# A routed patch-convolution kernel: pixel order inside the patch rows, and the order of the last image's ranking

### Which function is being tuned?

```python
g = x.reshape(8, 32, 4, 96, 96)                        # group norm, 32 groups
v = ((g - mean(g, (2, 3, 4))) / sqrt(var(g, (2, 3, 4)) + 1e-5)).reshape(x.shape)
pooled = v.reshape(b, c, gh, p, gw, p).mean(axis=(3, 5))
r1 = silu(bn(conv2d(pooled, rw1), rg1, rb1))
scores = sigmoid(conv2d(r1, rw2) + rbias2).reshape(b, num_patches)
top_vals, top_idx = top_k(scores, 144)
sel = patches[top_idx].reshape(b * k, c, 4, 4)
y = pixel_unshuffle(sel, 2)                            # 4 x c channels of 2 x 2 positions
y = silu(bn(conv2d(y, ew1), eg1, eb1))
y = silu(bn(conv2d(y, dww, groups=64, pad=1), dwg, dwb))
y = bn(conv2d(y, ew2), eg2, eb2)
refined = pixel_shuffle(y, 2).reshape(b, k, c, p, p) * top_vals
out = x + scatter(refined, top_idx)
```

### Which lines change?

The order inside a patch row becomes (i, j, c, r): the four pixels of a quadrant lie side by side for each channel. Six places follow from it. The pooling reads runs of four neighbouring floats, and reduces over the quadrants and the four pixels (two axes instead of one). The sum of the squares' strips reads runs of 16 neighbours. The transposes of the selected rows (`turn`) read every fourth float of a row (16 bytes apart) instead of 128 neighbours; the row is the stationary operand there. The weights, scales and biases of the last convolution, and the host's packing and unpacking, are permuted to match. VectorE did all five blocks of the pooling before as well, and still does.

The second part is order. For the last image TensorE transposes the scores (`own_scores`) right behind the logits and the previous image's `find`, ahead of the network of tile 4; VectorE runs the last ranking ahead of the two additions (`refine`) of tile 4 and not behind them; and TensorE runs the last `find` ahead of the transposes of tile 5 and not behind them.

```diff
--- before.py
+++ after.py
@@ -371,13 +371,13 @@
                 block_in(dve, n, g)
                 if n and g == 0:
                     dve.wait_ge(turned_parts, n)
-                nc.vector.tensor_reduce(parts[0:p, g, :], block(n, g)[0:p, :].rearrange("p (s c) -> p c s", c=C),
-                                        AX.X, ALU.add).then_inc(part_ready, 1)
+                nc.vector.tensor_reduce(parts[0:p, g, :], block(n, g)[0:p, :].rearrange("p (q c r) -> p c q r", q=4, c=C),
+                                        AX.XY, ALU.add).then_inc(part_ready, 1)
 
             def group_squares(n):
                 dve.wait_ge(strip_ps, 2 * NRB * (n + 1))
-                nc.vector.tensor_reduce(strip_sum[:, :], strips[:, :].rearrange("p (x g k) -> p g x k", x=4, k=C // GROUPS),
-                                        AX.XY, ALU.add).then_inc(strips_read, 1)
+                nc.vector.tensor_reduce(strip_sum[:, :], strips[:, :].rearrange("p (g k) -> p g k", g=GROUPS), AX.X,
+                                        ALU.add).then_inc(strips_read, 1)
                 dve.wait_ge(strips_read, n + 1)
                 nc.vector.tensor_copy(group_sq[:, :].rearrange("p (g k) -> p g k", k=C // GROUPS),
                                       strip_sum[:, :].unsqueeze(2).broadcast_to([C, GROUPS, C // GROUPS])).then_inc(group_sq_ready, 1)
@@ -485,7 +485,7 @@
             for t in range(B + EXPERT + 2):
                 a, n, r, m = t, t + 1, t - RANKED, t - EXPERT
                 ranks = 0 <= r < B
-                if m > 0:
+                if m > 0 and r != B - 1:
                     refine(m - 1, 1)
                 if a < B:
                     group_squares(a)
@@ -528,13 +528,16 @@
                 if n < B:
                     pool_block(n, 0)
                     pool_block(n, 1)
+                if r == B - 1:
+                    refine(m - 1, 0)
+                    refine(m - 1, 1)
                 if ranks:
                     indices(r)
                 if n < B:
                     pool_block(n, 2)
                     pool_block(n, 3)
                     pool_block(n, 4)
-                if 0 <= m <= B:
+                if 0 <= m <= B and a != B - 1:
                     refine(m, 0)
 
         @program.tensor
@@ -611,10 +614,10 @@
                     pe.wait_ge(gathered[m], 16)
                 if m:
                     pe.wait_ge(refined, 2 * m - 1 + j)
-                v = sel[m % SELS][:, :].rearrange("s (i j r c) -> s i j r c", i=2, j=2, r=4)
+                v = sel[m % SELS][:, :].rearrange("s (i j c r) -> s i j c r", i=2, j=2, r=4)
                 for i in range(2):
                     for r in range(4):
-                        done = nc.tensor.transpose(pairs[:, j, i, TILE * r:TILE * r + TILE], v[:, i, j, r, :], s_at("ident"))
+                        done = nc.tensor.transpose(pairs[:, j, i, TILE * r:TILE * r + TILE], v[:, i, j, :, r], s_at("ident"))
                 done.then_inc(turned_ps, 1)
 
             def conv1(m):
@@ -660,13 +663,17 @@
                     strip_sums(n, 0)
                 if a < B:
                     router(a)
+                if r == B - 1:
+                    find(r)
                 if 0 <= m:
                     turn(m, 0)
                     turn(m, 1)
                 if a < B:
                     logits(a)
-                if 0 <= r < B:
+                if 0 <= r < B - 1:
                     find(r)
+                if a == B - 1:
+                    own_scores(a)
                 if n < B:
                     strip_sums(n, 1)
                 if m == 0:
@@ -682,7 +689,7 @@
                     strip_sums(n, 3)
                 if 0 <= m:
                     conv2(m, 0)
-                if a < B:
+                if a < B - 1:
                     own_scores(a)
                 if 0 <= m:
                     conv2(m, 1)
@@ -732,14 +739,14 @@
     put(small, S_AT["rw1"], np.tile(np.asarray(L0_conv_rw1).reshape(RH, C).T, (1, COPIES)))
     put(small, S_AT["rw2"], np.broadcast_to(np.tile(np.asarray(L0_conv_rw2).reshape(RH, 1), (COPIES, 1)), (C, C)))
 
-    w2 = np.asarray(L0_conv_ew2).reshape(C, 4, HID).transpose(2, 1, 0).reshape(HID, 4 * C)
+    w2 = np.asarray(L0_conv_ew2).reshape(C, 4, HID).transpose(2, 0, 1).reshape(HID, 4 * C)
     put(wide, W_AT["w2"], np.concatenate([w2, w2]))
-    put(wide, W_AT["s2"], np.broadcast_to(np.asarray(L0_conv_eg2).reshape(C, 4).T.reshape(1, 4 * C), (C, 4 * C)))
+    put(wide, W_AT["s2"], np.broadcast_to(np.asarray(L0_conv_eg2).reshape(1, 4 * C), (C, 4 * C)))
     for row in range(2):
-        wide[row:C:HID, W_AT["e2"]] = np.asarray(L0_conv_eb2).reshape(C, 4).T.reshape(1, 4 * C)
+        wide[row:C:HID, W_AT["e2"]] = np.asarray(L0_conv_eb2).reshape(1, 4 * C)
 
     x = np.asarray(x)
-    patches = x.reshape(B, C, GH, 2, 2, GH, 2, 2).transpose(0, 2, 5, 3, 6, 4, 7, 1)
+    patches = x.reshape(B, C, GH, 2, 2, GH, 2, 2).transpose(0, 2, 5, 3, 6, 1, 4, 7)
     heads = np.broadcast_to(x[:, 0:HEADS, 0, 0].reshape(1, B, HEADS), (C, B, HEADS))
     arrays = {"in_patches": np.ascontiguousarray(patches).reshape(B * NP, ROW), "in_heads": np.ascontiguousarray(heads),
               "in_small": small, "in_wide": wide}
@@ -748,5 +755,5 @@
     args.append(nc.dram_tensor("out_x", (B * NP, ROW), F32, kind="ExternalOutput").ap())
     build(nc, *args)
     r = run_bass_kernel_spmd(nc, [arrays], core_ids=[0])
-    y = r.results[0]["out_x"].reshape(B, GH, GH, 2, 2, 2, 2, C)
-    return np.ascontiguousarray(y.transpose(0, 7, 1, 3, 5, 2, 4, 6)).reshape(B, C, HW, HW)
+    y = r.results[0]["out_x"].reshape(B, GH, GH, 2, 2, C, 2, 2)
+    return np.ascontiguousarray(y.transpose(0, 5, 1, 3, 6, 2, 4, 7)).reshape(B, C, HW, HW)
```

### Where does the old version spend its time?

One profiled execution on the slowest core, in us unless ns is written; L12 is line 12 of the kernel. 1 busy time (PEld: TensorE's weight loads), 2 busy tenths in 40 slices (PEclk: granted clock), 3 DMA queues, 4 the chain that ended last, 5 costly groups with the idle time before them and its releaser, 6 DMA issues.

```text
span 324.2 us, 3188 instructions
## 1 busy us (share of the span) xinstructions
PE 231.0 (71%) x1156; PEld 113.6 (35%) x1156; DVE 235.5 (73%) x347; ACT 161.2 (50%) x197; POOL 68.1 (21%) x78
## 2 busy tenths in 40 slices
PE   0848573786777898589488939893869748876760
PEld 0104113222341454335142613352346445543430
DVE  4992997999799799879999998999870550303320
ACT  4745743555728476556945683677317311223310
POOL 0040000430151052005301520252035044101101
PEclk9985755559555557598958986797767955679996
DMA  7999920299789949953999699689319849833023
GB/s 277 339 411 349 402 94 0 97 346 405 304 294 385 419 195 344 413 248 159 319 403 394 267 338 392 292 334 279 148 39 369 254 193 316 347 136 129 18 113 129
DMA packets 13535, 86.67 MB, mean 267 GB/s; under 512 B 2768, under 2 KB 2896, under 8 KB 3152
## 3 DMA queue, kind: packets, MB, share of 16 engines
q0 software_dynamic: 7840, 47.19, 40.2%
q1 hardware_dynamic: 5680, 39.28, 30.6%
HBM read 48.71 MB, written 47.19 MB: 296 GB/s over the span
## 4 chain that ended last, share of the span: by engine, by line
PE 43%; DVE 30%; ACT 15%; issue 8%; DMA 2%; POOLq 0%; POOL 0%; SPq 0%; DVEq 0%; ACTq 0%
DVE parts L374 17%; PE strips L550 9%; DVE onehot L422 6%; PE finds L605 6%; ACT squares L291 5%; PE pairs L625 5%; PE pairs L646 5%; PE pairs L634 4%; PE pairs L617 3%; PE misc L559 3%; PE pairs L643 2%; PE misc L566 2%; DVE onehot L445 2%; ACT sel_t L317 2%; PE misc L585 2%
## 5 line engine op out<-in xcount | busy, mean ns | idle before, releaser
L374 DVE TENSOR_REDUCE parts<-x 128x128 f32<-128x2048 f32 (+1 forms) x40 | 145.0, 3675 | 3.1 <-DMA x<-in_patches 3.1
L291 ACT ACTIVATE squares<-x,neg_shift 128x1024 f32<-128x1024 f32 (+1 forms) x80 | 87.8, 1143 | 45.1 <-PE strips L550 40.9
L550 PE MATMUL strips<-squares,s_ones 128*32 128x512 f32 (+1 forms) x320 | 80.0, 832 | 16.6 <-ACT squares L291 16.6
L469 DVE SCALAR_TENSOR_TENSOR sel<-pairs,coef,sel 128x1024 f32<-128x1024 f32 x18 | 22.8, 1283 | 51.8 <-PE pairs L646 51.8
L266 POOL DMA_INDIRECT out_x<-x,keep x40 | 39.0, 976 | 40.8 <-DVE keep L433 31.1
L241 POOL TENSOR_TENSOR rstd<-var_eps,minus_half 128x1 f32<-128x1 f32 x8 | 8.0, 1006 | 132.0 <-DVE var_eps L399 132.0
L317 ACT ACTIVATE sel_t<-pairs,shift,rstd 128x1024 f32<-128x1024 f32 (+7 forms) x32 | 24.4, 831 | 19.3 <-PE pairs L617 19.1
L422 DVE SCALAR_TENSOR_TENSOR onehot<-score,small,order 128x576 uint8<-128x576 f32 (+1 forms) x40 | 31.6, 812 | 0.3
L634 PE MATMUL pairs<-h,taps 128*128 128x128 f32 x72 | 15.0, 373 | 22.4 <-ACT h L325 22.4
L550 PEld LDWEIGHTS strips<-squares,s_ones 128*32 128x32 f32 (+1 forms) x320 | 10.9, 123 | 52.5 <-ACT squares L291 38.1
L625 PE MATMUL pairs<-sel_t,small 128*64 128x256 f32 x144 | 24.2, 496 | 5.0 <-ACT sel_t L317 5.0
(11 more groups left out here) (71 smaller groups left out, 190.3 us busy)
## 6 DMA issues: line engine op xcount, KB each, us to landing
x<-in_patches SPq DMA_DIRECT2D x32, 1024.0 KB, 12.2
x<-in_patches SPq DMA_DIRECT2D x8, 512.0 KB, 9.0
sel<-in_wide SPq DMA_DIRECT2D x1, 768.0 KB, 17.6
small<-in_small SPq DMA_DIRECT2D x1, 656.0 KB, 14.4
out_x<-x,keep POOLq DMA_INDIRECT x40, 7.2
sel<-in_patches,index POOLq DMA_INDIRECT x9, 14.2
out_x<-sel,index POOLq DMA_INDIRECT x9, 12.5
heads<-in_heads SPq DMA_DIRECT2D x1, 64.0 KB, 1.8
```

Of the source, the lines that this page charges most:

```text
L291: nc.scalar.activation(squares[h % HALVES][0:p, :], block(n, g)[0:p, ROW // 2 * (h % 2):ROW // 2 * (h % 2) + ROW // 2], ACT.Square, bias=n ...
L374: nc.vector.tensor_reduce(parts[0:p, g, :], block(n, g)[0:p, :].rearrange("p (s c) -> p c s", c=C), AX.X, ALU.add).then_inc(part_ready, 1)
L469: nc.vector.scalar_tensor_tensor(out=v, in0=pairs[:, j], scalar=coef[:, m:m + 1], in1=v, op0=ALU.mult, op1=ALU.add).then_inc(refined, 1)
L550: done = nc.tensor.matmul(strips[32 * x:32 * x + 32, :], s_ones[0:p, :], squares[h % HALVES][0:p, 512 * y:512 * y + 512], start=g == 0, st ...
```

### How long did it take before?

| | before |
|---|---|
| time, median of three runs | 325.65 us |
| the profiled execution: its time / its span | 326.01 us / 324.2 us |
| busy: TensorE (PE) / its weight loads (PEld) / VectorE (DVE) / ScalarE (ACT) / GpSimd (POOL) | 231.0 / 113.6 / 235.5 / 161.2 / 68.1 us |
| VectorE pooling (L374), 40 instructions | 145.0 us, shortest 3578 ns, longest 3809 ns |
| TensorE waited for that pooling, at the transposes of L559 | 11.0 us in all, 3 times |
| the transposes of L559 begin at | 24.47, 52.31, 80.11, 108.31, 141.45, 171.78, 202.38, 233.14 us |
| ranking of the last image on VectorE | 257.58 to 263.9 us |
| first convolution of the four last tiles (L625) begins at | 268.66, 284.76, 297.66 us, and one more behind |
| mean granted TensorE clock | 0.739 of full speed |

### What happened to the run time?

Run time went down by 4.3%.

| | before | after |
|---|---|---|
| time, median (lowest to highest, 4 runs each) | 325.33 us (324.52 to 326.1) | 311.49 us (309.36 to 312.89) |
| ratio | | 0.9569, 95% interval 0.9507 to 0.9632 |
| the profiled execution: time / span | 326.01 / 324.2 us | 312.89 / 311.1 us |
| busy: PE / DVE / ACT | 231.0 / 235.5 / 161.2 us | 229.2 / 180.6 / 160.7 us |
| TensorE's matmuls waited for the pooling | 11.0 us, 3 times | 0 us |

The change made the kernel 13.8 us faster. VectorE gave up 54.9 us of work, four times as much.

What follows compares the result with a forecast made beforehand. It took TensorE's idle time for the pooling to bind three images, TensorE and ScalarE alternating to bind the later ones, and the late ranking to delay the tail: 325.65 - 11.0 - 4.5 + 1 = about 311 us, between 305 and 323.

Steps and rivals of the forecast that it cites:

- a shorter pooling: Pooling on VectorE: TensorE's idle time for it at three images would go, a gain capped at 11.0 us.
- an earlier last ranking: Tail: 6.3 us of ranking run beside tile 4's network, so find and next convolution start earlier, about 4.5 us gained.
- dearer transposes: Transposes of selected rows: strided weight loads, priced by no profile row, allowed 0.1 us for each of nine tiles, 1 us.
- put at nothing: From the fourth image on: TensorE and ScalarE alternating bind an iteration, so a shorter pooling gives nothing.
- The forecast of 2.2 to 2.7 us: One pooling of 2048 floats, read in runs of four, against 3677 ns before; VectorE gives up 40 to 58 us.
- the strips' matmuls and ScalarE's squares set the pace behind that idle time: First three images: these bind once TensorE's idle 4.05, 5.37 and 1.61 us are gone, capping the gain at 11.0 us.
- 4.05 us forecast: First image: TensorE's idle time for the pooling, taken as the most that could be gained there.
- 1.61 us forecast: Third image: TensorE's idle time for the pooling, taken as the most that could be gained there.
- the time of the next convolution: Tail: find starts near 257 us, transposes and normalising follow, the convolution starts near 264 instead of 268.66 us.
- forecast 0.9 us: Tail: the network of tile 4 is pushed back by about this much while TensorE awaits the scores.
- the rival: Strided weight loads slow by 0.75 ns a float, some 2 us a tile, 18 us, for 327 us; slower given 0.08.

### Why was the prediction right, and where it missed?

The forecast was 311 us, between 305 and 323, by a shorter pooling (11.0 us), an earlier last ranking (4.5 us) and dearer transposes (-1 us). Measured: 311.49 us, against 325.33. The total is right, and none of its three terms quite is: the first three images gave less than forecast, which two iterations behind them, put at nothing and 2.2 us shorter in the traces, in part made good; the tail gained by another way than forecast; and a tile's strided transposes cost twice what was allowed. That the sum came within 0.5 us is partly luck.

**The main cause is the pooling's reading pattern.** Reading runs of four neighbouring floats in place of single floats 512 bytes apart took one pooling of 2048 floats from 3677 to 2271 ns, 1.80 to 1.11 ns a float. With that pattern alone put back into the changed kernel, the time rose from 311.49 to 321.65 us, 10.2 of the 13.8 us. The forecast of 2.2 to 2.7 us came from another reduction in the profile, 512 floats in runs of four in 679 ns, and held. The two measured times agree with the Trainium skill, page "Advanced Engine Details and Errata", section "SBUF Cachelines", by which reads that fall in one 16-byte line go at full speed and reads that take a new line each time pay for it.

**Most of the gain in work was no gain in time.** That was forecast from one column: of 235.5 us of VectorE only the 11.0 us for which TensorE stood idle at the transposes of the pooled sums could come back. VectorE gave up 54.9 us and the kernel 13.8. From the fifth image on an iteration takes 30.3 to 30.8 us before and 30.4 to 30.8 after.

**The first three images gave 7.3 us, not 11.0.** The step "the strips' matmuls and ScalarE's squares set the pace behind that idle time" failed twice.
- First image: 4.05 us forecast. The transposes came 3.4 us sooner, but the mean behind them only 1.8 us (26.84 to 25.05 us), since ScalarE stood until 23.58 us for the last convolution's weights, ahead of the pooled sums in its order. With that wait moved behind them the mean began at 22.68 us and the second image's transposes 2.4 us sooner.
- Third image: 1.61 us forecast, none measured; the interval from the second to the third transposes was 27.80 us before and 27.84 after. Before, TensorE's granted clock was 0.92 from 72 to 80 us, while VectorE held it up anyway, and blocks of strips took 2.1 us; after, it was 0.50 from 44 to 96 us, the lower of the two levels (1.2 GHz), and the same blocks took 2.7 to 3.0 us. The last two blocks and the small matmuls between them were 1.7 us longer, about what the pooling gave back. Two more kernels with the slow pooling bear it out, the one before with only the order changed and the changed one with only the old pattern: there the clock was 0.50 from 72 to 80 us, TensorE did not wait for the pooling at the third transposes at all, and the interval was 27.84 us in both. With matmuls added in TensorE's idle places the clock over 24 to 100 us rose from 0.54 to 0.78, and this interval fell to 25.60 us.

So the 11.0 us were the idle time of one execution, and that of others was less. In those two kernels with the slow pooling TensorE waited 8.2 and 8.3 us, and by the fourth transposes the change had brought 8.2 us. Between the fourth and the fifth the interval was 33.1 us before and 31.8 after, but it was 31.9 and 32.0 us in the two kernels just named, so this 1.3 us is not shown to be the pooling's.

The eighth transposes came 9.4 us sooner in the traces, where two traces of the same work up to there differed by 1.2 us. The kernel with the new rows and the old order, 7.8 us faster than before, has them at the same 223.8 us. By medians the new rows are worth 7.8 us (alone, 324.62 to 316.83), and the pooling's pattern 10.2 us (put back, 321.65 against 311.49).

**The tail gave about its 4.5 us by another way.** The order alone, put into the kernel before, took it from 324.62 to 320.21 us, 4.4 us; in the whole change the tail lost 3.7 us. The step that failed is the time of the next convolution. It was forecast near 264 us of the old span, 30.9 us behind the last transposes of pooled sums; it began 36.6 us behind them, 1.1 us later than before. Part of it is the tile ahead, whose first convolution waits for the scores: forecast 0.9 us, measured 1.2 (14.1 to 15.3 us behind the transposes). The rest are three pieces which the forecast time leaves about as long as they mostly were at the full clock, and which ran at the lower level or near it: the network of the tile ahead (11.6 us from its first convolution to the find, where it was 9.1 us to the end of its last convolution), the last find (4.70 us, not 2.5), and the transposes (3.45 us, not 2.2). In four other kernels with the new order the find took 2.9 us and that convolution began 33.9 to 34.2 us behind the transposes, 1.3 to 1.7 us sooner than before; the network took its 11.6 us there too. Behind it the order turned out right: TensorE no longer stands 5.14 us for VectorE's ranking, the stretch after no longer runs wholly at the lower level, and the first convolution of the tile after that starts 48.0 us behind those transposes, not 51.7. Over eight kernels the find starts 26.8 to 27.0 us behind them with the new order (six kernels) and 30.9 with the old (two), and from them to the end it takes 85.3 to 87.4 us against 91.1 and 91.3.

**The strided transposes cost twice what was allowed a tile, and far less than the rival said.** The rival had loads slowed by 0.75 ns a float, 1.5 us a tile (and a time of 327 us, where its own terms, 325.65 - 11.0 - 4.5 + 18, give 328). VectorE's float cost 0.69 ns more when strided, and one load of TensorE did slow, from 142 to 212 ns, 0.55 ns a column. But loads run beside the matmul before them, and sixteen went from 1.95 to 2.16 us, 0.2 us a tile; 0.1 was allowed. The kernel whose transposes read neighbours again took 309.4 and 313.5 us, no faster than the one that has them strided.

What stays open: why the clock falls where it does, and whether that is what spreads the runs of the changed kernel over 3.5 us, where those of the kernel before lie within 1.6, 2.4 and 3.0 us in three sets. Open too is how much of the 2.4 us at the first image's weights would last to the end: the kernel without that wait took 308.8 to 313.1 us.

### What carries over to other kernels?

Price an engine's saving by the idle time that the engine behind it shows for it, and then ask what stands second in line at each of those places: another engine's wait in program order, or the clock. When a layout is chosen, look at which operand of which engine gets the long stride; a reduction of floats one by one at 512 bytes costs 1.6 times that in runs of four, while weight loads that run beside matmuls made sixteen transposes only a tenth longer. An idle time read from one execution can be larger in that one than in others: here 11.0 us in one and 8.2 and 8.3 us in two with the same pooling. Durations read at TensorE's full clock need not hold for a stretch whose idle gaps have been moved.

### What did the runs show of the hardware?

VectorE's reduction reads 2048 floats at 1.80 ns each when every one lies 512 bytes from the last, and at 1.11 ns in runs of four. TensorE's load of 128 columns of floats takes 142 ns from neighbours and 212 ns at 16 bytes apart, at the full clock; at the lower level a load from neighbours takes 230 ns, the median of 110 to 120 us before, and a strided one the same 230 ns, the median of 224 to 260 us after. Fifteen added matmuls of 256 columns in the first three iterations made the kernel no slower (309.95 against 311.49 us). The clock that TensorE was granted from 24 to 100 us was 0.78 with them and 0.54 without, and the iteration ahead of the third transposes took 25.60 us instead of 27.84, while the ones beside it changed by -0.6 to +0.9 us.
